# Source positions by a join on TensorE in place of a node table and indirect lookups, and a new order of gathering and counting

### What does this kernel compute?

```python
# block 0: neighbour sums, then an MLP whose output is normalised over all nodes
neigh = segment_sum(h[src], dst)
y = relu(((1 + eps) * h + neigh) @ W1 + b1) @ W2 + b2
y = (y - mean(y, 0)) * rsqrt(var(y, 0) + 1e-5) * gamma + beta
x = layernorm(x + (x + relu(y)))
# block 1: three relational layers
for l in range(3):
    s = segment_sum(x[src], dst * R + edge_type)          # mean by (node, relation)
    s = s / max(count, 1)
    x = einsum('nrd,rde->ne', s, w_rel[l]) + x @ w_root[l] + bias[l]
    x = relu(x) if l < 2 else x
x = layernorm(x_in + x)
```

### What was edited?

Four things change together. (1) The node table and its 200 lookups go. In their place the counting steps hold a join: for each pair of edge columns TensorE spreads 128 sources over all partitions (`join_spread`), VectorE compares them with the first destination of every partition (`join_heads`), TensorE fetches the partition's list of destinations by a product with the difference of neighbouring lists (`join_fetch`), and VectorE finds the column (`join_match`); `positions` writes the result into the records. (2) Source rows are gathered behind 12 of the 25 groups of destinations, and the destination groups, with and without neighbours, are counted among the nodes. (3) `DENSE_ONLY` goes from 1 to 4, so no `early` group is left and the `dense` round behind the edges holds four groups; `slot_indices` moves from behind the last edge group to ahead of edge group 20. (4) Edges are packed as 196 columns (`TC`) in place of 200, and slots as 220 (`TSC`) in place of 224, so each series of indirect DMAs is four shorter.

The diff, cut to its core:

```diff
 EP = P * TE
-PE_FULL = E // TE
-PADS, SPARE = EP - E, 6
+TC = -(-E // (P * 4)) * 4
+PE_FULL, PE_REST = divmod(E, TC)
+PADS, SPARE = P * TC - E, 4
+SORT_T = 4
...
+TSC = -(-(E // HP + R) // 2)
...
-DENSE_ONLY = 1
+DENSE_ONLY = 4
 EARLY = GD - MIXED - DENSE_ONLY
...
-COUNTED = [("node", g) for g in range(GD)] + [("base", g) for g in range(GE)] + [("sum", g) for g in range(GE)]
-FREE_STEPS = GD + GE
-EARLY_STEPS = 45
-HOT_STEPS = 75
-TABLE_STEP = HOT_STEPS + 2
+FIRST_DST = 12
+GATHERED = [("dst", g) for g in range(FIRST_DST)] + [("src", g) for g in range(GE)] + [("dst", g) for g in range(FIRST_DST, GE)]
+FREE_STEPS = 80
+EARLY_STEPS = 5
+FREE_NODES = FREE_STEPS - FIRST_DST
+
+
+def counting_order():
+    nodes = iter([("node", g) for g in range(GD)])
+    order = [next(nodes) for _ in range(16)]
+    for g in range(FIRST_DST):
+        order += [("base", g), next(nodes), next(nodes)]
+    order += [next(nodes) for _ in range(FREE_STEPS - len(order))]
+    for g in range(FIRST_DST):
+        order += [("sum", g), next(nodes)]
+    for g in range(FIRST_DST, GE):
+        order += [("base", g), ("sum", g)] + [n for _, n in zip(range(1 + (g < FIRST_DST + 5)), nodes)]
+    return order
+
+
+COUNTED = counting_order()
+PAIRS = TC // 2
+JOIN_STEPS = 75
+JOINED_STEP = JOIN_STEPS + 2
+INDEX_STEP = 20
 
 assert ROWS == BLOCK and BLOCKS <= P
...
@@ -588,7 +641,11 @@
             tt(keep[:, :], dsti[:, :], dprev[:, :], ALU.is_equal)
             tt(last[:, :], dsti[:, :], dnext[:, :], ALU.not_equal)
             dve.tensor_copy(relf[:, :], reli[:, :])
+            ts(src1[:, :], srci[:, :], 1.0, None, ALU.add)
+            ts(heads[:, :], dsti[:, 0:1], 1.0, None, ALU.add)
+            ts(join_rows[:, TE:TE + 1], edge1[:, 0:1], -1.0, None, ALU.add)
             step(dve.memset(rec[:, :, :], 0.0), "dst_clamped")
+            step(stt(join_rows[:, 0:TE], dsti[:, :], 1.0, last[:, :], ALU.add, ALU.mult), "join_ready")
             scan(openk[:, :], keep[:, :], keep[:, :], 1.0, ALU.min, ALU.min)
 
             step(stt(tmpf[:, :], last[:, :], -float(BIG), dsti[:, :], ALU.mult, ALU.add))
...
@@ -659,10 +716,10 @@
             step(ts(eps1[:, :], eps1[:, :], 1.0, None, ALU.add), "eps")
 
 
-            ts(lo_i[:, :], dsti[:, :], BLOCK - 1, None, ALU.bitwise_and)
-            step(ts(hi_i[:, :], dsti[:, :], BLOCK.bit_length() - 1, None, ALU.logical_shift_right))
-            dve.tensor_copy(block_lo[:, :], lo_i[:, :])
-            step(dve.tensor_copy(block_hi[:, :], hi_i[:, :]))
+            dve.wait_ge(s_pe, 5)
+            dve.tensor_copy(src_turn[:, 0:P], bank[6][:, 0:P])
+            dve.tensor_copy(src_turn[0:TE - P, P:2 * P], bank[6][0:TE - P, P:2 * P])
+            step(dve.tensor_copy(join_rows[:, :], bank[7][:, 0:TE + 1]), "join_set")
...
@@ -680,24 +737,46 @@
                 rv = rows[:, :].rearrange("p (t d) -> p t d", d=D)
                 tt(rv, rv, late, ALU.mult).then_inc(st_x0, 1)
 
+            def join_heads(m):
+                dve.wait_ge(spread, m + 1)
+                if m >= 2:
+                    dve.wait_ge(rows_met, 2 * m - 2)
+                ts(reached[m % 2][:, :], bank[6][:, :], heads[:, 0:1], None, ALU.is_ge).then_inc(heads_met, 1)
+
+            def join_match(q):
+                dve.wait_ge(rows_met, q + 1)
+                for k in range(2):
+                    t, lo = 2 * q + k, k * (TE + 1)
+                    if q or k:
+                        dve.wait_ge(pair_done, 3 * q + k)
+                    stt(match[:, :], bank[7][:, lo:lo + TE], src1[:, t:t + 1], column1[:, :], ALU.is_equal, ALU.mult,
+                        accum_out=at_column[:, t:t + 1]).then_inc(pair_done, 1)
+                dve.tensor_copy(at_row[:, 2 * q:2 * q + 2],
+                                bank[7][:, 0:2 * TE + 2].rearrange("p (k w) -> p k w", k=2)[:, :, TE]).then_inc(pair_done, 1)
+
+            def positions():
+                dve.wait_ge(pair_done, 3 * PAIRS)
+                step(tt(at_row[:, 0:TC], at_row[:, 0:TC], at_column[:, 0:TC], ALU.add))
+                step(stt(rec[:, 0:TC, 1], at_column[:, 0:TC], 0.0, at_row[:, 0:TC], ALU.is_gt, ALU.mult), "records_ready")
+
             def stat_step(k):
                 if k < COUNT_ALL:
                     prepare(k)
-                for t in hot_tiles(k):
-                    if t >= 4:
-                        dve.wait_ge(hot_used, t - 3)
-                    ts(hot_hi[t % 4][:, :], iota_hi[:, :], block_hi[:, t:t + 1], None, ALU.is_equal)
-                    ts(hot_lo[t % 4], iota_lo[:, :], block_lo[:, t:t + 1], None, ALU.is_equal).then_inc(hot_made, 1)
+                for i in join_items(k):
+                    if i >= 2:
+                        join_match(i - 2)
+                    if i % 2 == 0 and i < PAIRS:
+                        join_heads(i // 2)
                 n = k - 2
                 if n >= 0:
                     dve.wait_ge(st_y, n + 1)
-                    dve.bn_stats(ybn[:, n * 6:(n + 1) * 6],
+                    dve.bn_stats(ybn[:, moments_of(n)],
                                  bank[2 * (n % SU)][:, 0:4 * stat_rows(*COUNTED[n])]).then_inc(st_done, 1)
 
...
-            def table():
...
                 stat_step(k)
             k = EARLY_STEPS
             for g in range(GE):
                 neighbours(g)
                 for _ in range(SU):
-                    if k == TABLE_STEP:
-                        table()
+                    if k == JOINED_STEP:
+                        positions()
                     if k < FREE_STEPS:
...
 
             for g in range(GE):
+                if g == INDEX_STEP:
+                    slot_indices()
                 edge(g)
-            slot_indices()
...
 
             for n in range(2 * GE):
-                b, g = n % XRING, n % GE
+                b, (kind, g) = n % XRING, GATHERED[n]
                 if n >= XRING:
                     pool.wait_ge(x_put[b], 16 * nth_use(n - XRING, XRING))
-                if n >= GE + XRING:
-                    pool.wait_ge(summed, T * (g - XRING + 1))
-                index = dclamp if n < GE else srci
-                for k in range(T):
+                    if GATHERED[n - XRING][0] == "src":
+                        pool.wait_ge(summed, T * (GATHERED[n - XRING][1] + 1))
+                index = dclamp if kind == "dst" else srci
+                for k in range(min(T, TC - g * T)):
                     pool.indirect_dma_start(
                         out=x_ring[b][:, k * D:(k + 1) * D], out_offset=None, in_=x[:, :],
                         in_offset=bass.IndirectOffsetOnAxis(ap=index[:, g * T + k:g * T + k + 1], axis=0)).then_inc(x_got[b], 16)
 
 
-            def look_up(g):
-                for k in range(T):
-                    t = g * T + k
-                    pool.indirect_dma_start(
-                        out=rec[:, t, 1:2], out_offset=None, in_=node_table[:, :],
-                        in_offset=bass.IndirectOffsetOnAxis(ap=srci[:, t:t + 1], axis=0)).then_inc(looked, 16)
-
             def to_slots(g):
-                for t in range(g * T, (g + 1) * T):
+                for t in range(g * T, min((g + 1) * T, TC)):
                     pool.indirect_dma_start(
                         out=slot_records[:, :],
                         out_offset=bass.IndirectOffsetOnAxis(ap=addr_i[:, t:t + 1], axis=0),
                         in_=rec[:, t, :], in_offset=None).then_inc(rec_out, 16)
 
-            pool.wait_ge(tab_out, 16 * 2)
-            for g in range(GE):
-                look_up(g)
-            pool.wait_ge(looked, 16 * TE)
-            pool.wait_ge(s_dve, DV["sorted"])
+            pool.wait_ge(s_dve, DV["records_ready"])
             pool.wait_ge(s_zero, 16 * 4)
             for g in range(GE):
                 to_slots(g)
-            pool.wait_ge(rec_out, 16 * TE)
+            pool.wait_ge(rec_out, 16 * TC)
             pool.dma_start(slot_rec[:, :, :].rearrange("p t w -> p (t w)"), record_view()).then_inc(s_rin, 16)
             pool.wait_ge(s_dve, DV["indices_ready"])
             for u in range(U):
...
                     if n >= RING:
                         pool.wait_ge(s_turned, n - RING + 1)
-                    for k in range(T):
+                    for k in range(min(T, TSC - j * T)):
                         pool.indirect_dma_start(
...
+            pe.wait_ge(s_dve, DV["join_ready"])
+            pe.transpose(bank[6][:, 0:P], src1[:, 0:P], ident[:, :])
+            pe.transpose(bank[6][0:TE - P, P:2 * P], src1[:, P:TE], ident[:, :])
+            done(mm(bank[7][:, 0:TE + 1], step_up[:, :], join_rows[:, :], start=True, stop=True))
             pe.wait_ge(s_dve, DV["sorted"])
             pe.wait_ge(s_wts, WTS)
+
+            def join_spread(m):
+                if m:
+                    pe.wait_ge(heads_met, m)
+                else:
+                    pe.wait_ge(s_dve, DV["join_set"])
+                for j in range(4):
+                    h, t = divmod(4 * m + j, P)
+                    n = min(P, TE - h * P)
```

(134 more changed lines are left out.)

130 lines of the change are left out of this document (61 added, 69 removed).

### What did one profiled run look like?

How to read it: one execution, slowest core, us unless ns; L and a number is a source line. 1 busy time by engine, 2 the same in 40 slices (tenths; PEclk the granted TensorE clock), 3 DMA queues, 4 the chain that set the end, 5 groups by cost and what they waited for, 6 DMA issues and landing times. The chain is left out here.

```text
span 3099.2 us, 31644 instructions
## 1 busy us (share of the span) xinstructions
PE 1571.3 (51%) x7551; PEld 1070.5 (35%) x7551; DVE 1882.3 (61%) x6795; ACT 696.3 (22%) x1433; POOL 2292.2 (74%) x2317
## 2 busy tenths in 40 slices
PE   0198987835561057564454566544477764450000
PEld 0044443314440035443343444443355543340000
DVE  7866865637992045446674454566588886666441
ACT  0043343412220024331112333211133331110000
POOL 7777777777777677767776777677677767775776
PEclk9999999967875568886776887777699996775555
DMA  5588897734563067544333655433265642222110
GB/s 122 132 266 252 263 277 228 226 116 129 174 184 79 9 196 203 162 130 117 83 93 100 175 160 163 111 90 86 68 173 164 179 133 65 66 53 60 48 42 19
DMA packets 343830, 418.13 MB, mean 135 GB/s; under 512 B 86955, under 2 KB 186364, under 8 KB 343516
## 3 DMA queue, kind: packets, MB, share of 16 engines
q1 hardware_dynamic: 223952, 269.70, 29.7%
q0 software_dynamic: 73040, 61.58, 9.6%
q10 hardware_dynamic: 46652, 84.82, 8.4%
HBM read 270.02 MB, written 190.89 MB: 149 GB/s over the span
## 5 line engine op out<-in xcount | busy, mean ns | idle before, releaser
L1422 POOL DMA_INDIRECT gath<-msg_rows,addr_i x600 | 597.1, 995 | 220.8 <-issue 208.4
L1411 POOL DMA_INDIRECT wide<-rows,row_i x448 | 451.2, 1007 | 138.7 <-issue 135.9
L1689 PE MATMUL bank<-ident,vr 128*128 128x128 f32 (+1 forms) x392 | 86.0, 359 | 563.7 <-DVE vr L850 563.5
L1456 ACT ACTIVATE lns<-lns,const 128x8 f32<-128x8 f32 (+1 forms) x267 | 79.9, 299 | 1208.2 <-DVE lns L833 1208.0
L990 DVE SCALAR_TENSOR_TENSOR vr<-vr,keep,gath 128x64 f32<-128x64 f32 x597 | 170.7, 286 | 207.9 <-DMA gath<-msg_rows,addr_i 189.0
L1411 POOL DMA_INDIRECT wide<-rows,first_i x224 | 219.7, 981 | 74.8 <-issue 67.7
L1436 POOL DMA_INDIRECT out_dram<-vr,last_i x200 | 206.4, 1032 | 83.1 <-issue 60.7
L1689 PEld LDWEIGHTS bank<-ident,vr 128*128 128x128 f32 (+1 forms) x392 | 56.8, 180 | 584.8 <-DVE vr L850 584.7
L1365 POOL DMA_INDIRECT rec<-node_table,srci x200 | 201.2, 1006 | 63.8 <-issue 63.8
L1371 POOL DMA_INDIRECT slot_records<-rec,addr_i x200 | 194.7, 974 | 65.4 <-issue 63.4
L974 DVE TENSOR_TENSOR ring_d<-bank,inv 128x256 f32<-128x256 f32 x168 | 66.5, 419 | 232.0 <-PE bank L1882 217.3
(11 more groups left out here) (289 smaller groups left out, 4331.7 us busy)
## 6 DMA issues: line engine op xcount, KB each, us to landing
tile_w<-rel_all SPq DMA_DIRECT2D x448, 96.0 KB
rel_w<-tile_w SPq DMA_DIRECT2D x168, 256.0 KB, 4.3
xr<-in_x_dram SPq DMA_DIRECT2D x101, 256.0 KB, 4.9
node_hid<-aT ACTq DMA_DIRECT2D x97, 256.0 KB
xr<-node_hid SPq DMA_DIRECT2D x94, 256.0 KB, 4.5
out_dram<-orow SPq DMA_DIRECT2D x94, 256.0 KB
msg_rows<-ring_d SPq DMA_DIRECT2D x84, 256.0 KB
rows<-ring_s ACTq DMA_DIRECT2D x56, 256.0 KB, 3.8
```

Source lines behind the costliest of these rows:

```text
L1411: pool.indirect_dma_start(out=wide[b][:, k * D:(k + 1) * D], out_offset=None, in_=rows_of[l][:, :], in_offset=bass.IndirectOffsetOnAxis(ap ...
L1422: pool.indirect_dma_start(out=gath[b][:, k * D:(k + 1) * D], out_offset=None, in_=padded_msgs[:, :], in_offset=bass.IndirectOffsetOnAxis(a ...
L1689: ins = pe.transpose(dest[:, j * p:(j + 1) * p], rows[0:p, j * P:(j + 1) * P], ident[0:p, 0:p])
```

### What were the times without the change?

| | |
|---|---|
| time, median of 3 runs | 3097.36 us (3095.92 to 3101.79) |
| profiled execution | 3101.02 us, span 3099.2 us |
| busy PE / DVE / ACT / POOL | 1571.3 / 1882.3 / 696.3 / 2292.2 us |
| chain that ended last, by engine | POOL 22%, issue 8%, DVE 4%, DMA 2% |

### Faster or slower?

Faster: a run takes 1.4% less time than it did.

| | before | after |
|---|---|---|
| time, median | 3098.19 us (4 runs, 3095.92 to 3101.79) | 3051.84 us (4 runs, 3049.52 to 3061.12) |
| span of the profiled execution | 3099.2 us | 3047.8 us |
| busy PE / DVE / ACT / POOL | 1571.3 / 1882.3 / 696.3 / 2292.2 us | 1614.6 / 1874.4 / 695.4 / 2045.9 us |

The ratio is 0.9855 (95% interval 0.9832 to 0.9878): about 46 us faster, where 137 us had been forecast. GpSimd lost 246 us of busy time (2292.2 less 2045.9), and most of it came back as waiting.

What follows compares the result with a forecast made beforehand. The prediction took counting through the edge groups to set the start of the layers, and GpSimd's queue the end. First slot product 100 us earlier plus 37 us from fewer DMAs made 137 us off, to 2960 us, range 2895 to 3025 us.

Steps and rivals of the forecast that it cites:

- Which chain would set the start of the layers: Ahead of the layers: with 265 us of lookups off GpSimd's queue, the chain from counting through the edge groups sets the start.
- GpSimd stands with four groups of slot rows fetched: At the first slot product, near 1020 us: GpSimd stands with four groups fetched, as it did before.
- The join would cost about as much as the one-hot products that it replaces, plus some waits: In the counting steps: join costs about the one-hot products plus some TensorE and VectorE waits, so counting ends near 695 us.
- Edge groups 20 us behind counting: Between counting and edge groups: without early groups the edges start about 20 us after counting ends.
- 231 us for them: In the edge groups on VectorE: they take 231 us, as before the change, and end at about 945 us.
- 75 us from them to the first slot product: Behind the edge groups: 75 us with four dense groups and their loads, against 43 us with one; product near 1020 us.
- 28 fewer indirect DMAs on GpSimd behind that point would all be won: Behind the first slot product: 28 indirect DMAs fewer, about 1.3 us each, save 37 us on the path setting the end.
- The way to the other side: In the join steps: TensorE and VectorE wait for each other, counting grows 150 us, time about 3110 us; chance of slower 0.03.

### Why was the prediction wrong?

The change made the kernel 46 us faster, from 3098.2 to 3051.8 us, where 137 us and 2960 us were forecast. It became faster because the 200 lookups left GpSimd's queue: the first slot product of the layers came 40.8 us earlier (1119.1 to 1078.3 us), and the stretch behind it became 10.6 us shorter. The main cause of the missing 91 us, with 48 of them, is the join inside the counting steps: for each pair of edge columns TensorE and VectorE hand results to each other and back, and wait for each other. Counting took 592 us after the change and 491 before.

- **Which chain would set the start of the layers: right.** The forecast said that without the lookups GpSimd's queue no longer decides, and counting and edge groups do. After the change GpSimd finished its record scatters at 863 us and then waited 140 us for the edge rows. It also said that GpSimd stands with four groups of slot rows fetched when the first slot product starts, as before; it does, but before the change it waited 0.3 us there, and now 33.4 us.
- **The join would cost about as much as the one-hot products that it replaces, plus some waits, with counting over near 695 us: this is the step that failed.** Counting ended at 755.6 us, 61 us later than forecast. The term that was mis-sized is the waits: 695 us left 53 us for them behind the 642 us before the change. With the join's products on TensorE alone, without VectorE's comparisons and matches and without the two engines' waits for each other, counting took 492.2 us, as before (282 us against 262 in the steps with the products, made good by 19 us in the steps behind). VectorE's part and the waits together put the end of counting 101 us later (655.0 us with the products alone, 755.6 us with all). With the same work in another order, TensorE's spread of the sources ahead of its fetch of the destinations and the second item of a step behind other work, counting ended at 698.0 us and the kernel took 2988.7 us. So at least 58 of the 101 us are waiting, not work. What remains of them, 43 us, is not divided here between VectorE's work and the waits still left: TensorE still stood 27.5 us of 300 in front of the fetch in that run.
- **The new order of gathers and counting is not what made counting longer.** With that order kept and the join left out, counting ended at 629.6 us, 126 us earlier than with the join. What the order is worth by itself is not shown.
- **A late start was overlooked.** Counting began 12.7 us later than before, since the edge indices arrived later. With the wide index loads split in two, the first comparison moved from 28.8 back to 16.9 us and the kernel took 3039.0 us. So 13 of the 61 us are this start, and 48 the join.
- **Edge groups 20 us behind counting, 231 us for them, 75 us from them to the first slot product: right.** Measured were 17, 231 and 75 us (755.6 to 772.3, to 1003.1, to 1078.3). The 231 us were read from the kernel before; the 75 us had no working behind them, so that they came out is in part luck. The forecast gave no cause for the 46 us that it read between counting and the early groups before the change, nor for the 20 us that it put in their place. Some 30 of the 46 were SP's queue, which issued the loads of these groups only at 683 us, behind copies of relation weights. That slack softened the miss: counting ended 113 us later than before, the edge groups started 48 us later, and the difference is about 30 us of slack and 35 us of early groups that are gone from there.
- **28 fewer indirect DMAs on GpSimd behind that point would all be won, 37 us: wrong.** The stretch from the first slot product to the end became 10.6 us shorter. GpSimd was busy nearly all the time, but at the end of each series it waits for the products, sums and stores of the last groups, and those did not end earlier by what its own series lost: the waits there grew by 31 us in sum (6.2, 4.6 and 5.4 us ahead of the message gathers, 9.3 us ahead of the two later layers, 5.2 us ahead of the final scatters). With 12 of the 28 put back the time did not rise (3048.6 us). The 10.6 us are read from one profile of each kernel; in the profiles of the five other kernels, which have the same stretch or 12 DMAs more, it was 10 to 18 us shorter than before the change.

The forecast's error adds up: 61 us from counting and 26 us from the trimmed DMAs (37 less 10.6) are 87 us; 2960 and 87 are 3047 us, against 3051.8 measured. The way to the other side that the forecast named, the two engines waiting for each other at every join step, is what happened, at a smaller size: it put 150 us of growth on counting, and counting grew by 101. Its 3110 us are 2960 and 150, so they count the 150 us on top of the 695 us, which already held 53 us of waits; by that count the measured excess is 61 us, 13 of them the late start.

In the changed kernel every fetch of the join is written to one PSUM bank (`bank[7]`), so a fetch waits until the match before it has read the bank. The Trainium skill, "Perfetto Trace Analysis", section "Matmuls", says that independent groups of matmuls should rotate through different PSUM banks, so that their evacuation overlaps the next group's products. The trace shows the wait that comes without it: TensorE stood 60.2 us of 300 in front of the fetch until VectorE's match was done. No run here rotated the banks, so what that would give back is not shown; the order within the step was changed in its place.

### What carries over to other kernels?

Work that passes back and forth between two engines is to be sized by its cycle of dependences, not by the busy time of either engine: here VectorE was busy for 182 of 300 us and TensorE still waited 62 us for it. Write down the order in which each engine meets its waits, and put other work between a result and its use. When a queue that seemed to bind is cut, look for the next bound at once; here it was the other chain, and behind that, near 700 us, an issuing queue whose loads stood behind copies in program order. A gap in the profile before the change, like the 46 us between counting and the next groups, should get a cause before it is carried into a sum. A shorter series saves time only if what waits at its end also comes earlier.

### What was not expected of the hardware?

Loads of 127 partitions were slow. The view of the DMA engines from 5 to 35 us, in 40 slices of 0.75 us, after the change:

```profile
GB/s 0 0 0 0 0 6 15 21 23 23 21 21 22 21 22 21 22 21 21 23 76 90 22 23 21 23 23 23 23 23 17 0 0 0 0 0 22 22 24 34
```

and before the change, from 5 to 24 us, in slices of 0.475 us:

```profile
GB/s 0 0 0 0 0 0 0 0 15 40 116 111 118 115 111 91 89 93 93 61 0 0 0 0 0 0 0 0 0 0 0 0 17 45 18 24 32 12 25 35
```

About the same number of bytes went at some 22 GB/s in place of 110 to 118 for the three loads of 125 partitions and about 90 for the two of 124. Only the load of 126 partitions (`dprev`), behind three of 127 and ahead of one, was faster: the slices of 76 and 90 GB/s hold it, and within them it was over in about half a microsecond (184 GB/s from 20.5 to 21.0 us). The short loads of one row that follow one of 127 partitions also held SP's queue for 1.43 to 4.42 us each (longest at the issue of `dsti`), where with the wide loads split they took 0.25 us. The Trainium skill, "DMA: Bandwidth & Descriptors", section "Why a DMA increments its semaphore by 16 and not by 1", says that a transfer uses the largest number of DMA engines up to 16 that divides the slowest dimension of both its sides, here the partition count, and that 127 partitions go to one engine. The trace agrees: by that rule 125 partitions use 5 engines and 124 use 4, and 110 and 88 GB/s are five and four times 22. For the 126 partitions the rule gives 14 engines, and 184 GB/s fit it in direction only, being eight times 22.
